# The last layer norm moved into the loop of the second sums, in a graph network kernel on one core

### Which function is being tuned?

```python
edge_index = jnp.stack([src, dst])
# layer 0: degree-normalised sums over the edges and the node itself
src2, dst2 = concat(src, arange(n)), concat(dst, arange(n))
xw = x @ W0
deg = segment_sum(ones, dst2, n)
dinv = where(deg > 0, rsqrt(deg), 0)
msg = xw[src2] * (dinv[src2] * dinv[dst2])[:, None]
x1 = layernorm(x + relu(segment_sum(msg, dst2, n) + b0))
# layer 1: a message for every edge, summed at src
h = concat(x1[src], x1[dst], edge_attr) @ W1 + b1
h = layernorm(h) * gamma + beta
out = layernorm(x1 + segment_sum(relu(h), src, n))

def layernorm(x, eps=1e-5):          # over the 128 features
    return (x - mean(x)) / sqrt(var(x) + eps)
```

### What was edited?

- TensorE first adds a bias matmul into each of the four banks; ScalarE then copies x1 over them (`own_rows`), where before it copied zeros. Each emptied bank is refilled with the x1 rows of the bank that comes four later. x1 is loaded four to five chunks ahead.
- On emptying a bank, ScalarE copies its four blocks with a running sum into `z_sum`, takes the mean, squares the blocks less the mean with a running sum into `z_square`, takes the root into `z_dev`, and stores the bank (now x1 plus the sums).
- SyncE loads a chunk back when its two banks are stored, into one of four slots, and stores it to the output after VectorE has normalised it in place.
- VectorE's loop over the one-hots, now unrolled, normalises two chunks after each 16 steps from the 24th group of 16 on.
- In both sums GpSimd itself waits for its landed tiles, and for freed ring slots with counts that it reads from a table, every eight tiles; SyncE no longer does either. Landings are counted by groups of four tiles on four semaphores.

```diff
 RING = 64
-LANDING = 8
-FREE_LAG = 32
+LANDING = 4
+FREED = 8
+Z_SLOTS = 4
...
+        free_tab = [sb(f"free_tab{v}", [1, -(-tiles // FREED // 4) * 4], I32) for v in range(2)]
...
+        z_sum, z_mean, z_square, z_dev = (sb(n, [P, cols]) for n in ("z_sum", "z_mean", "z_square", "z_dev"))
...
+        x1_slot = [dense[:, k * ROWS:(k + 1) * ROWS, :] for k in range(HALF)]
+        z_slot = [dense[:, at:at + ROWS, :] for at in (32, 40, 128, 136)]
...
-            def land(got, ready):
-
-                def part(q, r):
-                    sp.wait_ge(got[q], r * 16 + 16)
-                    sp.sem_inc(ready, 1)
-                return part
-
-            def give_back(v, step, free):
-
-                def part(q, r):
-                    if q == LANDING - 1:
-                        last = sp.value_load(free_tab[v][0:1, bass.ds(r * LANDING + q, 1)], min_val=1, max_val=steps)
-                        sp.wait_ge(step, last)
-                        sp.sem_inc(free, 1)
-                return part
-
-            sp.wait_ge(t_table, TABLES)
-            over(sp, tiles, LANDING, (0, land(m_got, m_ready)), (-FREE_LAG, give_back(0, m_step, m_free)))
-
...
-            for k in range(SLOTS):
-                sp.dma_start(xin[k][:, :, :], node_rows(x1_dram, k)).then_inc(f_x[k], 16)
-            sp.wait_ge(t_table, 4 + TABLES)
-            over(sp, tiles, LANDING, (0, land(n_got, n_ready)), (-FREE_LAG, give_back(1, n_step, n_free)))
-
...
-            for k in range(ACC_BANKS):
-                sp.wait_ge(n_st[k], 16 * len(range(k, banks_n, ACC_BANKS)))
-
-            def load_f(k, i):
-                c = i * SLOTS + k
-                since(sp, f_add, c - SLOTS + 1)
-                sp.dma_start(ain[k][0:held(c), :, :], node_rows(osum, c)).then_inc(f_sums[k], 16)
-                if not isinstance(c, int) or c >= SLOTS:
-                    sp.wait_ge(f_out, c - SLOTS + 1)
-                    sp.wait_ge(f_out_act, c - SLOTS + 1)
-                    sp.dma_start(xin[k][0:held(c), :, :], node_rows(x1_dram, c)).then_inc(f_x[k], 16)
-
-            over(sp, chunks, SLOTS, (0, load_f))
-
-
-            for k in range(SLOTS):
-                sp.wait_ge(f_st[k], 16 * uses(k))
+            for c in range(HALF):
+                sp.dma_start(x1_slot[c][:, :, :], node_rows(x1_dram, c)).then_inc(f_x[c], 16)
+
+            def load_z(c):
+                k = c % Z_SLOTS
+                since(sp, f_st[k], c // Z_SLOTS * 16)
+                for n in (2 * c, 2 * c + 1):
+                    sp.wait_ge(n_st[n % ACC_BANKS], n // ACC_BANKS * 16 + 16)
+                sp.dma_start(z_slot[k][0:held(c), :, :], node_rows(osum, c)).then_inc(f_z[k], 16)
+
+            def store_out(c):
+                k = c % Z_SLOTS
+                sp.wait_ge(f_out, c + 1)
+                sp.dma_start(node_rows(out, c), z_slot[k][0:held(c), :, :]).then_inc(f_st[k], 16)
+
+            for c in range(chunks + 2):
+                if c < chunks:
+                    load_z(c)
+                if c >= 2:
+                    store_out(c - 2)
+
+
+            for k in range(Z_SLOTS):
+                sp.wait_ge(f_st[k], 16 * len(range(k, chunks, Z_SLOTS)))
...
-            def gather_sorted(v, table, ring, free, ready, got):
-
-                for i in range(tiles):
-                    if i % HALF == 0:
-                        if i + HALF > RING:
-                            pool.wait_ge(free, -(-(i + HALF - RING) // LANDING))
-                        if i + HALF > LANDING:
-                            pool.wait_ge(ready, i + HALF - LANDING)
-                    nc.gpsimd.indirect_dma_start(
-                        ring[:, i % RING * D:(i % RING + 1) * D], None, table,
-                        bass.IndirectOffsetOnAxis(lists[v][:, i:i + 1], 0),
-                        bounds_check=None, oob_is_err=True).then_inc(got[i % LANDING], 16)
+            def gather_sorted(v, table, ring, step, ready, got):
+
+                for n in range(groups):
+                    at = n * HALF - RING
+                    if at >= 0 and at % FREED == 0:
+                        if at == 0:
+                            pool.wait_ge(t_table, 4 * v + TABLES)
+                        if at % (4 * FREED) == 0:
+                            until = nc.values_load_multi_w_load_instructions(
+                                free_tab[v][0:1, at // FREED:at // FREED + 4], engines=[mybir.EngineType.Pool],
+                                min_val=1, max_val=steps,
+                                skip_runtime_bounds_check_because="counts of one and more, masked")[1]
+                        pool.wait_ge(step, until[at // FREED % 4] & 1023)
+                    if n >= 2:
+                        pool.wait_ge(got[(n - 2) % LANDING], (n - 2) // LANDING * 16 * HALF + 16 * HALF)
+                        pool.sem_inc(ready, HALF)
+                    for i in range(n * HALF, n * HALF + HALF):
+                        nc.gpsimd.indirect_dma_start(
+                            ring[:, i % RING * D:(i % RING + 1) * D], None, table,
+                            bass.IndirectOffsetOnAxis(lists[v][:, i:i + 1], 0),
+                            bounds_check=None, oob_is_err=True).then_inc(got[n % LANDING], 16)
+                for n in (groups - 2, groups - 1):
+                    pool.wait_ge(got[n % LANDING], n // LANDING * 16 * HALF + 16 * HALF)
+                    pool.sem_inc(ready, HALF)
...
-            gather_sorted(1, msg_dram, rings[1], n_free, n_ready, n_got)
-            def add_f(k, i):
-                pool.wait_ge(f_sums[k], i * 16 + 16)
-                pool.wait_ge(f_x[k], i * 16 + 16)
-                nc.gpsimd.tensor_tensor(xin[k][:, :, :], ain[k][:, :, :], xin[k][:, :, :], ALU.add).then_inc(f_add, 1)
-
-            over(pool, chunks, SLOTS, (0, add_f))
+            gather_sorted(1, msg_dram, rings[1], n_step, n_ready, n_got)
...
@@ -639,6 +626,11 @@
             over(pe, groups, DEEP, (1, hidden), (3, turn_in))
 
 
+            pe.wait_ge(e_scaled, groups)
+            for k in range(ACC_BANKS):
+                last = nc.tensor.matmul(bank[k][:, :, :], ones_row[:, :], bias_row[1][:, :, :], start=False, stop=True,
+                                        skip_group_check=True)
+            last.then_inc(n_open, 1)
             walk(1, 0, steps // HOT_RING, n_ready, n_bank, n_hot, n_step)
 
 
@@ -693,29 +685,24 @@
                 clear_bank(k).then_inc(m_bank, 1)
             act.wait_ge(t_table, TABLES)
 
-            def empty(v, table, step, emptied, out_of, stored):
...
-
-
-            over(act, banks_n, ACC_BANKS, (0, empty(1, osum, n_step, n_bank, n_out, n_st)))
-
-
-            def dev_f(k, i):
-                c = i * SLOTS + k
-                act.wait_ge(f_stat, c + 1)
-                since(act, f_rstd, c - 1)
-                nc.scalar.activation(dev[k % 2][:, :], spread[k % 2][:, :], ACT.Sqrt, bias=eps_sb[:, :],
-                                     scale=1.0 / D).then_inc(f_dev, 1)
-
-            def normal_f_act(k, i):
-
-                act.wait_ge(f_shift, i * SLOTS + k + 1)
-                since(act, f_st[k], i * 16)
-                for j in range(ACT_LAST):
-                    last = nc.scalar.activation(dout[k][:, j, :], xin[k][:, j, :], ACT.Identity,
-                                                bias=shift[k % 2][:, j:j + 1], scale=rstd[k % 2][:, j:j + 1])
-                last.then_inc(f_out_act, 1)
-
-            def store_f(k, i):
-                c = i * SLOTS + k
-                act.wait_ge(f_out_act, c + 1)
-                act.wait_ge(f_out, c + 1)
-                act.dma_start(node_rows(out, c), dout[k][0:held(c), :, :]).then_inc(f_st[k], 16)
-
-            over(act, chunks, SLOTS, (0, normal_f_act), (1, dev_f), (0, store_f))
+            def own_rows(n):
+
+                c, half, k = n // 2, n % 2, n % ACC_BANKS
+                if half == 0:
+                    act.wait_ge(f_x[c % HALF], c // HALF * 16 + 16)
+                nc.scalar.copy(bank[k][:, :, :], x1_slot[c % HALF][:, half * HALF:(half + 1) * HALF, :]).then_inc(
+                    n_bank, 1)
+
+            def load_own(c):
+                act.wait_ge(n_bank, 2 * (c - HALF) + 2)
+                act.dma_start(x1_slot[c % HALF][0:held(c), :, :], node_rows(x1_dram, c)).then_inc(f_x[c % HALF], 16)
+
+            act.wait_ge(n_open, 1)
+            for n in range(ACC_BANKS):
+                own_rows(n)
+            act.wait_ge(t_table, 4 + TABLES)
+            for n in range(banks_n):
+                k, at = n % ACC_BANKS, n * HALF
+                act.wait_ge(n_step, act.value_load(evac_tab[1][0:1, n:n + 1], min_val=1, max_val=steps))
+                if n % 2 == 0 and n // 2 + HALF + 1 < chunks:
+                    if n == 0:
+                        load_own(HALF)
+                    load_own(n // 2 + HALF + 1)
+                since(act, n_st[k], n // ACC_BANKS * 16)
+                for a in range(HALF):
```

(124 more changed lines are left out.)

### What does the profiler show before the change?

The page is one execution under the profiler, slowest core; times in us unless marked ns, Lnnn a source line. Parts: engine busy times, 40 slices in busy tenths (PEclk is TensorE's granted clock), DMA queues, the critical chain, the costliest instruction groups (busy, mean ns, idle before and its releaser), DMA issues. The chain is left out here.

```text
span 2940.4 us, 46572 instructions
## 1 busy us (share of the span) xinstructions
PE 1650.6 (56%) x9716; PEld 1418.4 (48%) x9717; DVE 1651.8 (56%) x6890; ACT 1095.6 (37%) x3001; POOL 1615.3 (55%) x1634
## 2 busy tenths in 40 slices
PE   7700445655579996666666666666645555551000
PEld 2200345555568885555555555655545555551000
DVE  9998556784567775334334434334343333336996
ACT  8995012345467774222222222222222222222332
POOL 0001677777500001777777777777757777775442
PEclk9955666688899998788787878788878777775555
DMA  1095123334357673333333333333333333336884
GB/s 68 20 404 223 51 73 86 101 118 131 104 212 255 242 251 132 96 106 106 103 109 103 103 109 103 103 109 103 105 120 105 100 109 103 105 103 230 312 305 182
DMA packets 202096, 411.86 MB, mean 140 GB/s; under 512 B 37737, under 2 KB 89309, under 8 KB 202029
## 3 DMA queue, kind: packets, MB, share of 16 engines
q1 hardware_dynamic: 88456, 154.43, 15.5%
q0 software_dynamic: 50176, 102.86, 13.7%
q10 hardware_dynamic: 63396, 153.90, 13.5%
HBM read 257.17 MB, written 153.87 MB: 140 GB/s over the span
## 5 line engine op out<-in xcount | busy, mean ns | idle before, releaser
L567 PE MATMUL acc<-dense,got_a 128*128 x3136 | 559.7, 353 | 427.2 <-SPq L339 307.5
L567 PEld LDWEIGHTS acc<-dense,got_a 128*128 128x128 f32 x3136 | 519.7, 260 | 467.8 <-issue 467.5
L461 POOL DMA_INDIRECT got_a<-x_dram,src_safe x392 | 369.8, 943 | 494.0 <-DMA x_dram<-dense 374.9
L442 POOL DMA_INDIRECT dense<-y_dram,list_y x392 | 383.0, 977 | 403.4 <-DVE list_y L1009 277.3
L442 POOL DMA_INDIRECT dense<-msg_dram,list_m x392 | 372.3, 950 | 139.3 <-issue 115.2
L461 POOL DMA_INDIRECT got_b<-x_dram,dst_safe x392 | 370.9, 946 | 119.5 <-issue 119.5
L1076 DVE TENSOR_SCALAR got_a<-iota_h,key_rel 128x128 f32<-128x128 f16 x784 | 177.5, 312 | 316.1 <-PE acc L567 315.6
L1076 DVE TENSOR_SCALAR got_a<-iota_h,dense 128x128 f32<-128x128 f16 x784 | 174.2, 306 | 179.7 <-PE acc L567 178.5
L705 ACT ACTIVATE dense<-acc,dinv 128x128 f32<-128x128 f32 x392 | 111.7, 368 | 384.5 <-PE acc L567 374.5
L1202 DVE BATCH_NORM_STATS2 stats<-bank 128x6 f32<-128x128 f32 x196 | 43.6, 284 | 299.8 <-PE bank L635 299.8
L1202 DVE BATCH_NORM_STATS2 stats<-acc 128x6 f32<-128x128 f32 x196 | 43.6, 284 | 295.3 <-PE acc L635 295.3
(11 more groups left out here) (186 smaller groups left out, 3452.8 us busy)
## 6 DMA issues: line engine op xcount, KB each, us to landing
dense<-in_x SPq DMA_DIRECT2D x96, 512.0 KB, 7.1
agg<-dense ACTq DMA_DIRECT2D x98, 256.0 KB, 2.1
msg_dram<-msg ACTq DMA_DIRECT2D x98, 256.0 KB, 2.4
osum<-dense ACTq DMA_DIRECT2D x98, 256.0 KB, 2.2
ea<-in_edge_attr SPq DMA_DIRECT2D x97, 256.0 KB
y_dram<-dense ACTq DMA_DIRECT2D x48, 512.0 KB, 8.7
dense<-agg SPq DMA_DIRECT2D x48, 512.0 KB, 5.2
x_dram<-dense ACTq DMA_DIRECT2D x48, 512.0 KB, 4.5
```

Source lines behind the costliest of these rows:

```text
L442: nc.gpsimd.indirect_dma_start(ring[:, i % RING * D:(i % RING + 1) * D], None, table, bass.IndirectOffsetOnAxis(lists[v][:, i:i + 1], 0), ...
L461: nc.gpsimd.indirect_dma_start(got[g][k][:, :], None, x1_dram, bass.IndirectOffsetOnAxis(safe[side][:, t:t + 1], 0), bounds_check=None, oo ...
L567: nc.tensor.matmul(acc_flat[:, bass.ds(to[k], D)], hots[k][:, :], rings[v][:, bass.ds(of[k], D)], start=False, stop=True, skip_group_check ...
```

### How fast was the old version?

| what | value |
|---|---|
| time, median of 3 (lowest to highest) | 2940.89 us (2938.21 to 2941.25) |
| time of the profiled execution | 2942.24 us |
| its span | 2940.4 us |
| PE / DVE / ACT / POOL busy | 1650.6 / 1651.8 / 1095.6 / 1615.3 us |
| PE busy, GB/s moved, 2240 to 2660 us (second sums) | 242.56 of 420 us, 104 GB/s |
| PE busy, GB/s moved, 2660 to 2940 us (last layer norm) | 2.54 of 280 us, 265 GB/s |

### Faster or slower?

The edit saved 7.3% of the run time.

The changed kernel takes 2725.95 us, median of 4 runs (2724.01 to 2727.42), against 2941.07 us of the kernel before beside it: ratio 0.9269, 95% interval 0.9253 to 0.9285. The profiled execution has a span of 2722.2 us, 218.2 us less than before.

The account below looks back on a forecast made before the run. The prediction took ScalarE, at 5.9 us a bank, to replace GpSimd as the second sums' pace. Its terms: 2941 - 255 (tail) + 80 (ScalarE) + 10 (tracking) = 2776 us; forecast 2775 us, between 2705 and 2850.

Parts of the forecast that it names:

- The main cause: Last layer norm, alone for the final 280 us behind the GpSimd-paced second sums' loop, moves into it; some 255 us go.
- ScalarE becomes the pace: Second sums' loop: ScalarE's added work takes 5.9 us a bank over GpSimd's 5.1; 98 banks, 578 us, about 80 us more.
- just fit: Second half of the second sums' loop: VectorE's normalising and the added loads and stores fit beside 104 GB/s.
- The tail: Behind the second sums' loop: about 25 us stay for the last chunks' deviation, store, load, normalising and store.
- GpSimd's tracking: Both sums' loops: GpSimd's own ring tracking costs some 10 us in each.
- The way to a slower kernel: Second sums' loop: costly ScalarE accumulation, stalled one-hots and saturated queues make 8 us a bank, about 2990 us; slower 0.05.

### Why was the prediction right, and where its terms were not?

The prediction said faster, 2775 us in a range of 2705 to 2850; the time is 2725.95 us.

**The main cause.** The prediction named it rightly: the last layer norm stood alone behind a loop that GpSimd paces at 1.25 us a gather while the other engines and the queues idle, and in the loop it costs little. In the kernel before 283.7 us stood behind the last gather, in the changed one 47.5, while the loop grew only from 491.8 to 512.9 us. With the normalising and most of its loads and stores put back behind the loop, and the preloaded x1 and ScalarE's statistics left in it, the kernel took 2835.75 us: half of the gain is the overlap of these. The other half is the additions, the statistics and the load of x1 leaving the tail, which cost the loop nothing either (492.7 us from the first gather to the last); how it divides among them no run shows.

**The step that failed: ScalarE becomes the pace.** The prediction added the new operations and DMA issues up to 4.5 us for a bank, put 1.4 us on top for the sums' read-out and for waits, and so had ScalarE at 5.9 us a bank over GpSimd's 5.1, about 80 us more. Where ScalarE doesn't wait for TensorE, the trace has 4.56 us from one bank's start to the next, and 4.94 us at every second bank, where a load of x1 is issued: 4.75 us on the mean, so the allowance was worth 0.25 us and not 1.4. The operations of a bank take 3.9 us from the first copy's start to the end of the square root for its deviation, where the sum had some 4.0; 0.65 or 1.03 us follow until the next bank, where it had the rest for DMA issues. A read-out is a row of its own of 0.19 to 0.22 us, but it overlaps the next copy; copies with read-outs start every 0.24 to 0.27 us, no more than the 285 ns busy per copy without a sum. ScalarE stayed under the pace, by 0.25 us of GpSimd's 5.0. What 5.9 us would have cost was about right: with two more copies for each bank, 5.88 us a bank, the kernel took 2779.0 us.

**The loop's added 21 us came from a term set to nothing.** The prediction had the added loads and stores "just fit" beside the gathers. They do fit in bandwidth, but at 0.90 of the DMA engines' time a wait for a gather's landing in the chain of waits goes from 2.2 us to 5 to 7 us, and GpSimd waits ahead of each group of four gathers, 5.0 us of its time, for the group two back. With that wait moved to four groups back alone, the gathers took 492.8 us again and the kernel 2707.5 us. The Trainium skill, in "DMA: Bandwidth & Descriptors", section "Queues, rings and completion order", says that a DMA engine takes turns between the queues it has work for, a packet at a time. This trace fits it: between 2430 and 2660 us the packets of the two hardware queues took 50.1% and 24.0% of the engines' time and those of the gathers' queue 17.5%, so the gathers kept coming, only later. No run tells it from another order of service.

**The tail: 25 us left was right from the last bank on, and short ahead of it.** The prediction left 25 us of tail, for the last bank's root, store, load, normalising and store. From the end of ScalarE's last square root, which gives the last bank's deviation (2696.5 us), to the end of the span it is 26 us. But between the last gather's start and that point lie 22 us, where in the kernel before the last bank was emptied and cleared 7 us after the last gather. The timelines of VectorE, and below it of TensorE, in the changed kernel show a part of it:

```profile
2681.57 2.14 DVE L1235 TENSOR_SCALAR dense<-dense,z_mean,rstd 128x128 f32<-128x128 f32 x8 [5.55 <-DMA dense<-osum]
2683.63 3.22 DVE L1077 TENSOR_SCALAR got_a<-iota_h,key_rel 128x128 f32<-128x128 f16 x16
...
2708.98 2.14 DVE L1235 TENSOR_SCALAR dense<-dense,z_mean,rstd 128x128 f32<-128x128 f32 x8 [12.30 <-DMA dense<-osum]
```

```profile
2684.66 5.64 PE L554 MATMUL acc<-dense,got_a 128*128 x32 [6.20 <-DVE got_a L1077]
```

The last 16 one-hots stand in program order behind a chunk whose sums are still being loaded, and TensorE waits 6.2 us for them. Of the rest, 3.8 us go by until ScalarE begins the last bank but one, and 8.0 us are the work of ScalarE on the last two banks, one after the other: 3.4 us each and 1.2 us between them. This is read from the trace; no run took it apart.

**GpSimd's tracking** was put at some 10 us in each loop, of which the sum held only one. It costs nothing: alone it gave 2941.5 us, a ratio of 0.9995 (0.9985 to 1.0006). The waits and increments go into the 0.3 us that GpSimd leaves between two gathers anyway: 0.30 us stand ahead of a gather with a wait as ahead of one without.

By terms, in spans: 255 us were to go from the tail and 236 went; 80 were to come by ScalarE and 21 came, by late landings; 10 were to come by tracking and none came, with 3 us less ahead of the loop. ScalarE's term was too large by 59 us, tracking's by 10, and the 3 us ahead of the loop had no term; the tail's error, 19 us, went the other way. Together that is 53 us, and the forecast was 50 us too slow by the median times, whose difference is 3 us less than the spans'. That the tail's error made up for a part of the others is luck. The way to a slower kernel, 8 us for a bank, was nowhere near: the mean distance of banks in the changed kernel is (2696.2 - 2177.7) / 97 = 5.3 us, though the DMA engines were busy for 0.90 of the second half.

### What carries over to other kernels?

In this kernel a stage that stood alone behind a loop was nearly free inside it, because each engine's added work for one turn stayed under the turn of the engine that sets the pace. To forecast that, add up the work per turn, turns with an extra DMA issue too; an allowance on top that no row shows cost this forecast some 60 us. When a tail's traffic moves into a loop with gathers, look at how far back the issuing engine waits for landings: here the bandwidth sufficed while a wait two groups back didn't. Work that waits for a load and stands in program order ahead of what the pacing chain needs can be paid for at the loop's end, as the 6.2 us of TensorE's wait here.

### What did the runs show of the hardware?

- Reading ScalarE's running sum out is a row of 0.19 to 0.22 us of its own, but a copy with its read-out starts every 0.24 to 0.27 us, so the row overlaps the next copy. Squares from SBUF with a bias and a running sum start every 0.39 us or so (390 ns mean).
- A load that ScalarE issues between two banks lengthened its turn by 0.38 us (4.94 for 4.56 us).
- With the DMA engines busy for 0.90 of the time at 312 GB/s, the chain stood at a gather's landing for 5 to 7 us instead of 2.2. With four groups of look-back instead of two, at 0.92 and 323 GB/s, the gathers kept the rate that they had without the traffic (492.8 us for 391 steps, 491.8 before).
